# The residual of the second stage, copied in DRAM into the output and joined there by an accumulating store

## What was changed

SyncE no longer loads the residual into `acc`: it copies it from x1 into the granule's place in the output, DRAM to DRAM, with four DMAs of 128 KB as before. TensorE adds only tap 1 in each half, so that the sum that reaches `acc` lacks the residual. GpSimd, when it has added its five products, itself issues the store of `acc`, as a DMA that adds to what lies in the output; it waits for its last addition and for the copy of this granule. VectorE waits, before it first writes a slot of `acc`, for the store of the granule four before it. SyncE no longer waits for GpSimd's sums.

```diff
-        def load_resid(i, n):
+        def copy_resid(i, n):
 
             u, q4, r = (n // GRANS) % UNITS, n % GRANS, n % ACC_RING
             if not first(i, n - ACC_RING + 1):
                 wait_apart(sp, sp_apart, stored[r], i * (16 * N_GRAN // ACC_RING) + 16 * (n // ACC_RING))
-            img = i + n // N_GRAN
+            img, at = i + n // N_GRAN, n % N_GRAN
             for q in range(BANDS):
                 src = x1[img].rearrange("(m e) h w -> e m (h w)", m=CM)[
                     :, q4 * QM:(q4 + 1) * QM, (q * 16 + u * UR) * W:(q * 16 + (u + 1) * UR) * W]
-                dst = acc[32 * q:32 * q + 32, r, :].rearrange("p (m n) -> p m n", m=QM)
+                dst = out[img, at, 32 * q:32 * q + 32].rearrange("p (m n) -> p m n", m=QM)
                 sp.dma_start(dst, src).then_inc(resid_in[r], 16)
-
-        def store(i, n):
-            wait_apart(sp, sp_apart, p_added, i * (NP * N_GRAN) + NP * (n + 1))
-            img, m = (i + n // N_GRAN, n % N_GRAN) if n >= 0 else (i - 1, n + N_GRAN)
-            sp.dma_start(out[img, m], acc[:, n % ACC_RING, :]).then_inc(stored[n % ACC_RING], 16)
...
-                    load_resid(i, n + 2)
-                if not (begin and n == 0):
-                    store(i, n - 1)
+                    copy_resid(i, n + 2)
...
-        def add_two(i, n, half):
+        def add_one(i, n, half):
 
             pe.wait_ge(own, i * (OWN * N_GRAN) + OWN * n + OWN // 2 * half + 2)
-            if half == 0:
-                pe.wait_ge(resid_in[n % ACC_RING], i * (64 * N_GRAN // ACC_RING) + 64 * (n // ACC_RING + 1))
-            nc.tensor.matmul(ps[:, D_BANK, :], same, acc[:, n % ACC_RING, half * HALF:(half + 1) * HALF],
-                             start=False, stop=False, skip_group_check=True)
             nc.tensor.matmul(ps[:, D_BANK, :], same, prod_d[:, 0, :], start=False, stop=True, skip_group_check=True)\
                 .then_inc(pe_added, 1)
...
+        def store(i, n):
+            r = n % ACC_RING
+            pool.wait_ge(p_added, i * (NP * N_GRAN) + NP * (n + 1))
+            pool.wait_ge(resid_in[r], i * (64 * N_GRAN // ACC_RING) + 64 * (n // ACC_RING + 1))
+            nc.gpsimd.dma_start(out[i, n], acc[:, r, :], accum_op=ALU.add).then_inc(stored[r], 16)
...
                     nc.gpsimd.tensor_tensor(acc[:, r, :], acc[:, r, :], prod_p[:, k % P_RING, :], ALU.add).then_inc(p_added, 1)
                     if more and (n, j) == RSTD_AT:
                         t_rstd_of(i + 1)
+                store(i, n)
...
             dve.wait_ge(own, g + 5)
+            if a == 0 and not first(i, n - ACC_RING + 1):
+                dve.wait_ge(stored[r], i * (16 * N_GRAN // ACC_RING) + 16 * (n // ACC_RING))
             nc.vector.tensor_tensor(acc[:, r, half], ps[:, D_BANK, :], prod_d[:, 2, :], ALU.add).then_inc(own, 1)
```

More of the change, by code:

```diff
@@ L681, in _, with period @@
             load_x(0, c)
-        load_resid(0, 0)
-        load_resid(0, 1)
+        copy_resid(0, 0)
+        copy_resid(0, 1)
         load_x(1, 0)
-        def period(i, more=True, ahead=True, begin=False):
+        def period(i, more=True, ahead=True):
             for n in range(N_GRAN):
@@ L692, in period @@
                 if more or n + 2 < N_GRAN:
-                    load_resid(i, n + 2)
-                if not (begin and n == 0):
-                    store(i, n - 1)
-        period(0, begin=True)
+                    copy_resid(i, n + 2)
+        period(0)
         with sp.Fori(1, B - 2) as i:
@@ L701, in _ @@
         period(B - 1, more=False, ahead=False)
-        store(B - 1, N_GRAN - 1)
         for r in range(ACC_RING):
+            sp.wait_ge(resid_in[r], 64 * B * N_GRAN // ACC_RING)
             sp.wait_ge(stored[r], 16 * B * N_GRAN // ACC_RING)
@@ L851, in period @@
                 u = n // GRANS
-                add_two(i, n, 0)
+                add_one(i, n, 0)
                 if n % GRANS == 0 and not (begin and n == 0):
@@ L863, in period @@
                         values(2)
-                add_two(i, n, 1)
+                add_one(i, n, 1)
                 if more:
```

## The program it belongs to

```python
x = x + _L0_conv_ref(_gn(x), L0_conv_kernel)      # blur: 4x4 kernel on every channel by itself
x = x + _L1_conv_ref(_gn(x), w_v, w1, gamma, beta, w2, b2)

def _L1_conv_ref(x, ...):                          # k = 3: nine taps, their weights made per pixel
    t = jax.nn.relu(group_norm(d4_1x1(x, w1), gn_gamma, gn_beta, cmid))
    wgt = jnp.einsum('oi,bighw->boghw', w2, tr) + b2[None, :, None, None, None]
    wv = ...                                       # wgt, turned and mirrored per group element
    xv = d4_1x1(x, w_v)
    pats = unfold_patches(xv, k).reshape(b, G, gc, 8, k * k, h, w)
    out = (wv * pats).sum(axis=4)                  # nine products per output element
    return out.reshape(b, G * gc * 8, h, w)
```

## Where the time went without the edit

| | |
|---|---|
| time, median of 3 runs (lowest to highest) | 5196.06 us (5190.89 to 5196.19) |
| profiled execution: its time, its span | 5190.41 us, 5188.6 us |
| mean granted TensorE clock | 0.961 |
| PE, PEld busy | 4650.8 us (90%), 1648.4 us (32%) |
| DVE busy | 4464.1 us (86%) |
| ACT busy | 2864.1 us (55%) |
| POOL busy | 3903.4 us (75%) |
| HBM read, written | 404.21 MB, 268.44 MB |

### One profiled run, no edit

How to read it: one execution, slowest core, us unless ns; L and a number is a source line. 1 busy time by engine, 2 the same in 40 slices (tenths; PEclk the granted TensorE clock), 3 DMA queues, 4 the chain that set the end, 5 groups by cost and what they waited for, 6 DMA issues and landing times.

```text
span 5188.6 us, 117277 instructions
## 1 busy us (share of the span) xinstructions
PE 4650.8 (90%) x39036; PEld 1648.4 (32%) x39036; DVE 4464.1 (86%) x7761; ACT 2864.1 (55%) x4642; POOL 3903.4 (75%) x1952
## 2 busy tenths in 40 slices
PE   8999999978989898988989898989898989898965
PEld 3333333322333232333333232323232323232322
DVE  6777777734989898989899999989898989898998
ACT  7999999955444444444445454444444444444421
POOL 6888888833878787777777787778787868787888
PEclk9999999989999999999999999999999999999987
DMA  8999999943333233333333233333332323332321
GB/s 237 257 257 257 257 256 256 247 107 90 102 102 115 87 113 97 106 99 103 99 103 109 93 111 99 106 95 115 99 111 91 115 91 111 99 116 90 105 71 65
DMA packets 872972, 679.71 MB, mean 131 GB/s; under 512 B 560224, under 2 KB 822752, under 8 KB 856032
## 3 DMA queue, kind: packets, MB, share of 16 engines
q1 hardware_dynamic: 872416, 672.79, 44.2%
HBM read 404.21 MB, written 268.44 MB: 130 GB/s over the span
## 4 chain that ended last, share of the span: by engine, by line
PE 40%; DVE 16%; issue 12%; POOL 7%; ACT 3%; DVEq 0%; POOLq 0%; DMA 0%; SPq 0%; ACTq 0%
PE ps L801 8%; PE ps L748 7%; POOL acc L1054 7%; PE ps L803 6%; PE ps L738 6%; PE ps L789 5%; DVE prod_d L1105 5%; PE ps L776 5%; DVE prod_p L1105 4%; DVE ps L1149 3%; PE ps L763 2%; DVE ps L1105 2%; DVE six_t L1070 1%; DVE acc L1151 1%; ACT xh L901 1%
## 5 line engine op out<-in xcount | busy, mean ns | idle before, releaser
L1054 POOL TENSOR_TENSOR acc<-acc,prod_p 128x1024 f32<-128x1024 f32 x1280 | 3040.7, 2376 | 848.1 <-DVE acc L1151 701.0
L1105 DVE TENSOR_TENSOR prod_p<-ps,val 128x1024 f32<-128x1024 f32 x1280 | 1555.0, 1215 | 39.8 <-issue 27.8
L1105 DVE TENSOR_TENSOR prod_d<-ps,val 128x512 f32<-128x512 f32 x1536 | 1042.6, 680 | 10.7 <-ACT ps L959 10.7
L299 PE MATMUL ps<-xn,band 64*64 64x512 f32 x8192 | 948.0, 598 | 21.4 <-issue 12.9
L801 PE MATMUL ps<-acc,base 128*128 128x512 f32 x1024 | 620.6, 690 | 335.3 <-DVE prod_d L1105 311.2
L748 PE MATMUL ps<-xh,wh 128*32 128x512 f32 x6144 | 729.1, 602 | 70.5 <-ACT xm L909 24.8
L331 POOL TENSOR_TENSOR x_out<-x_out,x_in 128x512 f32<-128x512 f32 x512 | 636.4, 1275 | 0.0
L259 ACT ACTIVATE x_out<-ps 64x512 f32<-64x512 f32 x1024 | 606.2, 592 | 50.4 <-PE ps L299 28.7
L959 ACT ACTIVATE ps<-ps,b 128x256 f32<-128x256 f32 x576 | 236.7, 445 | 664.7 <-PE ps L789 661.4
L803 PE MATMUL ps<-prod_d,base 128*128 128x512 f32 x1024 | 589.4, 661 | 0.0
L776 PE MATMUL ps<-xm,base 128*32 128x256 f32 (+1 forms) x8192 | 574.8, 418 | 2.5 <-ACT xm L933 2.4
(11 more groups left out here) (76 smaller groups left out, 3706.8 us busy)
## 6 DMA issues: line engine op xcount, KB each, us to landing
x_in<-x SPq DMA_DIRECT2D x128, 1024.0 KB, 7.4
x<-x_out SPq DMA_DIRECT2D x256, 512.0 KB, 5.2
xr<-x SPq DMA_DIRECT2D x512, 256.0 KB, 3.4
acc<-x SPq DMA_DIRECT2D x1024, 128.0 KB, 3.1
out<-acc SPq DMA_DIRECT2D x256, 512.0 KB, 2.7
prod_p<-wsrc SPq DMA_DIRECT2D x1, 384.0 KB, 5.3
w<-w2t SPq DMA_DIRECT2D x1, 288.0 KB, 5.1
shift_m<-shifts SPq DMA_DIRECT2D x1, 256.0 KB, 5.7
```

Source lines behind the costliest of these rows:

```text
L299: mm = nc.tensor.matmul(ps[to:to + H2, 2 * two + t, :], band[rows, v, rows], group(xn[rows, k % N_RING, :], XP, W, v, 2 * two + x), start= ...
L1054: nc.gpsimd.tensor_tensor(acc[:, r, :], acc[:, r, :], prod_p[:, k % P_RING, :], ALU.add).then_inc(p_added, 1)
L1105: return nc.vector.tensor_tensor(dst.rearrange("p (m r w) -> p m r w", m=count, w=W), taps_of(tap).rearrange("p (m r w) -> p m r w", m=1, ...
```

## Timing with the edit

Change in run time: -2.6%.

The changed kernel takes 5057.56 us (median of 4 runs, 5053.35 to 5058.7) against 5193.48 us for the kernel before in the same session: a ratio of 0.9737, 95% interval 0.972 to 0.9754, or 136 us less. The profiled execution took 5058.6 us, its span is 5056.9 us.

The account below looks back on a forecast made before the run. The prediction took VectorE and TensorE as near saturation in the second stage, with VectorE the only bound after the change. Sum: 5196 - 165 - 15 + 4 = 5020 us, range 4965 to 5170; faster 0.75.

Parts of the forecast that it names:

- that term: Second stage: without the residual product, about 165 of VectorE's 229 us of waits for TensorE go, some 15 more in last image.
- about 75%: TensorE's busy share in the second stage after losing the residual product, 1.2 us per half, 620.6 us over 512 halves.
- The term of GpSimd: Issuing the accumulating store was assumed to take GpSimd 1 to 2 us, fit its slack and add 4 us.
- this slack: GpSimd's waiting for VectorE, 629 us, some 2.7 us per granule: additions take 11.9 us of about 15.4 us.
- The rival that GpSimd would become the bound: Store issue holds GpSimd 3.5 us, its granule takes 15.7 us, kernel ends about 5300 us; slower overall had chance 0.19.
- DMA was rightly left out: DMA engines a third busy, so the added output read should not matter; four acc slots allow a later-landing store.

## Looking back

### Why the prediction was right

**The main cause is TensorE's removed product.** VectorE and TensorE were both over 90% busy in the second stage and waited for one another. Taking 1.2 us of identity product out of each half let TensorE reach the remaining one in time. With a second product put back in the changed kernel, all else left as changed, the time was 5197.24 us; with one it is 5057.56 us. So beside GpSimd's store the product is worth 140 us, and the move of the residual and of the store alone is worth nothing (5197.24 against 5194.58 us before).

**The size of that term was right.** The prediction expected 165 us of VectorE's waiting for TensorE to go in the granules and 15 us in the last image, 180 us in all. In the traces the idle time before the first sum of a half fell from 254.1 to 68.1 us, by 186 us. Between 1280 and 4900 us the wait itself fell by 172.5 us (228.6 to 56.1); from 4900 us on, in the last image, only 7.6 us were there to go. TensorE fell to 83% busy and not to about 75% as said.

**The term of GpSimd was mis-sized.** The prediction said that VectorE becomes the only bound, that an issue of 1 to 2 us "fits this slack and costs only a few us at the end", and put 4 us into the sum, which no row gave. The issue itself was in the assumed range: 0.64 us until the last addition is seen and 0.88 us for the issue, 1.5 us per granule. Its price was 56 us: with SyncE's plain store in place of GpSimd's accumulating one, TensorE's saving and the DRAM copies kept, the kernel took 5001.75 us against 5057.56 us. That is 52 us more than the 4 us. The rest of the sum came out 14 us better than forecast (5001.75 us, where 5196 - 180 gives 5016 us), and 52 - 14 = 38 us is the difference between the 5020 us forecast and what came. The time lay inside the range because that reached up to 5170 us.

In VectorE's records the 56 us are about 44 us of idle time before its products for GpSimd (84.0 against 39.8 us), 17 us of longer busy time (4470.7 against 4453.7 us, 11 of them in two small operations on an image's statistics; why, no run shows) and 4 us at the end of the kernel, less 10 us of waiting for TensorE (68.1 against 78.2 us). The plain store takes away GpSimd's issue and the accumulation together. That GpSimd's time is what counts is shown for part of the 56 us: with the accumulating store kept and GpSimd's fifth addition cut to half its columns, 1.2 us less per granule, 31 us came back (5027.01 us), and VectorE's wait for GpSimd fell from 76.0 to 25.7 us.

The slack was misread as a mean. In one image of the kernel before, GpSimd's waits (in brackets) were very uneven, and three of its 16 granules had under 1 us to spare, less than the 1.5 us of the store:

```profile
3232.64 12.49 POOL L1054 TENSOR_TENSOR acc<-acc,prod_p 128x1024 f32<-128x1024 f32 x5 [6.87 <-DVE acc L1151]
...
3309.03 12.45 POOL L1054 TENSOR_TENSOR acc<-acc,prod_p 128x1024 f32<-128x1024 f32 x5 [0.90 <-DVE acc L1151]
3324.50 12.46 POOL L1054 TENSOR_TENSOR acc<-acc,prod_p 128x1024 f32<-128x1024 f32 x5 [3.02 <-DVE acc L1151]
3337.85 12.49 POOL L1054 TENSOR_TENSOR acc<-acc,prod_p 128x1024 f32<-128x1024 f32 x5 [0.89 <-DVE acc L1151]
...
3381.12 12.45 POOL L1054 TENSOR_TENSOR acc<-acc,prod_p 128x1024 f32<-128x1024 f32 x5 [0.89 <-DVE acc L1151]
```

And the change itself shortens the granules. The slack of 2.7 us was read at 15.4 us; without TensorE's product VectorE is busy 14.0 us per granule, and GpSimd's additions take 12.45 us. With the plain store, where the granules are as short as TensorE's saving makes them, GpSimd waited for VectorE 470.5 us in some 238 granules between 1280 and 4800 us, 2.0 us per granule, and in the stretch shown two of three granules had 0.9 us:

```profile
POOL acc L1051 <- DVE acc L1150: 470.5, 224, 6.2
```

```profile
3214.61 12.46 POOL L1051 TENSOR_TENSOR acc<-acc,prod_p 128x1024 f32<-128x1024 f32 x5 [3.07 <-DVE acc L1150]
3227.94 12.50 POOL L1051 TENSOR_TENSOR acc<-acc,prod_p 128x1024 f32<-128x1024 f32 x5 [0.88 <-DVE acc L1150]
3241.31 12.43 POOL L1051 TENSOR_TENSOR acc<-acc,prod_p 128x1024 f32<-128x1024 f32 x5 [0.87 <-DVE acc L1150]
```

So even at the new length the mean would have held the store's 1.5 us, and two of these three granules would not. VectorE's waiting for GpSimd in the changed kernel fits that: between 1280 and 4900 us it came in 94 pieces, 72.7 us together. How much of the 44 us is due to such granules and how much to the places where an image ends was not separated.

**The rival that GpSimd would become the bound was right in its mechanism.** It was priced with an issue of 3.5 us, at 5300 us. With the store issued as two DMAs, 1.7 us of issues per granule, GpSimd already sets the pace at 14.8 us a granule: the time rose to 5187.1 us and VectorE's wait for GpSimd to 223.2 us, so one more issue takes back 130 of the 136 us. The rival took the rest of GpSimd's round at 12.2 us; measured are 12.45 us of additions and 0.64 us before the issue.

**DMA was rightly left out.** The share of the DMA engines rose from 0.33 to 0.46 (with the plain store it is 0.33 again), and the store lands after 5.5 us instead of 2.7 us. None of VectorE's waits between 1280 and 4900 us ends on a DMA, and the idle time before its sum into `acc`, which waits for the store of four granules before, is 22.5 us with either store. SyncE's own waiting for the store grew from 244.5 to 1476.8 us between 1280 and 4800 us, but TensorE waited no longer for the loads in SyncE's queue (2.7 us over the kernel, before 3.0 us).

**TensorE's clock does not explain the 56 us.** Its mean granted share of full speed fell from 0.961 to 0.939, and the products for the next image got longer (626 against 602 ns for the largest group). But with the plain store the clock was just as low, 0.938, at 5001.75 us. Whether it holds up part of the 68 us that VectorE still waits for TensorE, no run shows.

The Trainium skill, page "DMA: Bandwidth & Descriptors", section "Latency and other measured facts", puts the first byte of a DMA from GpSimd at about 1 us and ascribes it to the emission by GpSimd's own cores. The 0.88 us recorded on GpSimd at each store are of that size; that the two are the same thing no run here shows.

### What to carry to other kernels

When work is taken from one of two engines that wait for each other, read the other engines' slack at the granule length that will hold afterwards, and granule by granule, not as a mean of the old waits: what the mean of 2.7 us would hide was a bound in granules with 0.9 us. A DMA issued by an engine that also computes is an instruction of that engine and is to be added to its round. With 512 KB per store it paid to issue it once: a second issue gave nearly the whole gain back.

### What the runs showed of the hardware

- The issue of an accumulating store is recorded with 0.88 us on GpSimd for 128 partitions x 4 KB, and with about 0.85 us for 64 partitions: with half the rows it is hardly shorter, so two DMAs cost nearly twice as much as one. In the granules about 0.64 us more pass between the end of the last addition and the issue.
- The accumulating store of 512 KB lands after 5.5 us, of 256 KB after 5.2 us; the plain store of 512 KB landed after 2.7 us.
- TensorE's granted clock was 0.96 between 1280 and 4900 us before the change and 0.94 to 0.93 after it, when TensorE waited 416.3 us for VectorE in front of the identity products instead of 224.7 us. In the changed kernel it is 1.00 in a stretch of products for the next image (3253 to 3268 us), and a pair of identity records takes 1.12 us there; it is 0.50 at the end (4997 to 5040 us), where the identity products are all that is left and TensorE stands idle 4 to 6 us before each pair, and a pair takes 2.07 to 2.08 us. These are the clock's two levels, 2.4 and 1.2 GHz (first the two stretches, as busy time of each engine, granted clock, DMA share and GB/s, then a pair of each):

```profile
3253.00:3268.00 15.00, 14.08 (x194) 6.69 (x194) 14.23 (x19) 6.58 (x14) 13.78 (x7) 1.00 0.55 127
```

```profile
4997.00:5040.00 43.00, 12.45 (x12) 3.01 (x12) 40.47 (x52) 0.00 (x0) 40.23 (x20) 0.50 0.34 57
```

```profile
3259.58 1.12 PE L792 MATMUL ps<-prod_d,base 128*128 128x512 f32 x2
```

```profile
4997.55 2.07 PE L792 MATMUL ps<-prod_d,base 128*128 128x512 f32 x2 [5.60 <-DVE prod_d L1101]
```
